# A routed expert tail in four groups of one batch each, with scatters two in flight

## What was changed

The tail has four groups of one batch each (4 x 64 = 256 blocks in place of 64 + 96 + 64 = 224). The offsets and places of batch b are worked out at step 6 of the eight that follow the batch; counting across the two batches of a group, and the copy of the first one's ranks, are gone. A scatter of choice k waits for the scatter of choice k of the tile before; until now both of a tile waited for both of the tile two before. The gathers of the last group may run four tiles ahead of the adds, those of the other groups two, as before. ScalarE adds the mean back to tiles 16 to 47 at products 40 to 55 and to the last 16 at 72 to 79.

```diff
-TAIL = ((0, TPB), (TPB, 2 * TPB), (3 * TPB, TPB))
+TAIL = tuple((b * TPB, TPB) for b in range(B))
 BLOCKS = [2 * tiles + E1 for _, tiles in TAIL]
...
-    NB, NX, NY, NS_, NO = 4, 4, 2, 2, 2
+    NB, NX, NY, NS_ = 4, 4, 2, 4
...
-    sent = [mem.sem(f"sent{s}") for s in range(NO)]
+    sent = [mem.sem(f"sent{k}") for k in range(2)]
...
-                    if t >= NO:
-                        pool.wait_ge(sent[t % NO], 32 * (t // NO))
                     for k in range(2):
+                        if t:
+                            pool.wait_ge(sent[k], 16 * t)
                         g_.indirect_dma_start(out=keep["xg"][g], out_offset=bass.IndirectOffsetOnAxis(ap=dest[:, k, t:t + 1], axis=0),
-                                              in_=X[:, t, :], in_offset=None).then_inc(sent[t % NO], 16)
+                                              in_=X[:, t, :], in_offset=None).then_inc(sent[k], 16)
             for g, (t0, tiles) in enumerate(TAIL):
                 quads = (base[g] + BLOCKS[g]) // NB
+                ahead = 2 if g < len(TAIL) - 1 else NS_
                 for k in range(NY):
                     pool.wait_ge(y_out[k], 16 * len(range(k, quads, NY)))
                 for t in range(t0, t0 + tiles):
-                    if t >= NS_:
-                        pool.wait_ge(added, t - NS_ + 1)
+                    if t >= ahead:
+                        pool.wait_ge(added, t - ahead + 1)
...
-                if p == 14:
-                    offsets(0)
-                    places(0)
-                if p == 17:
-                    name(0)
-                    weights(0)
-                if p == 22:
-                    keep_rank(1)
-                if p == 23:
-                    weights(1)
-                if p == 30:
-                    offsets(1)
-                    places(1)
-            places(2)
+                if b >= 0 and x == 6:
+                    offsets(b)
+                    places(b)
+                if p in (17, 25):
+                    name(p // 8 - 2)
+                    weights(p // 8 - 2)
             norms(3)
             scaled(3)
-            name(1)
+            name(2)
             first(3)
             second(3)
             count(3)
             less(3)
-            offsets(2)
+            offsets(3)
             places(3)
-            name(2)
+            name(3)
             weights(2)
             weights(3)
...
-                if 36 <= j < 60:
-                    restore(16 + 2 * (j - 36))
-                    restore(16 + 2 * (j - 36) + 1)
+                if 40 <= j < 56:
+                    restore(16 + 2 * (j - 40))
+                    restore(16 + 2 * (j - 40) + 1)
+                if 72 <= j < 80:
+                    restore(48 + 2 * (j - 72))
+                    restore(48 + 2 * (j - 72) + 1)
...
-                if n == 13:
-                    rank(0)
-                if n == 16:
-                    turn_which(0)
-                if n == 21:
-                    rank(1)
-                if n == 29:
-                    rank(2)
-            turn_which(1)
+                if n in (13, 21, 29):
+                    rank(n // 8 - 1)
+                if n in (16, 24, 32):
+                    turn_which(n // 8 - 2)
```

More of the change, by code:

```diff
@@ L1875, in tail @@
     group_of = [g for g, n in enumerate(BLOCKS) for _ in range(n)]
-    batch_group = [next(g for g, (t0, tiles) in enumerate(TAIL) if t0 <= b * TPB < t0 + tiles) for b in range(B)]
-    last_batch = [(t0 + tiles) // TPB - 1 for t0, tiles in TAIL]
     NQ = ALL // NB
@@ L1902, in tail @@
     nb, sa, sb_ = (mem.sb(n, [P, E1]) for n in ("nb", "sa", "sb"))
-    kept = mem.sb("kept", [P, TPB, E1])
     off, low, wcol = mem.sb("off", [P, E1]), mem.sb("low", [P, E1]), mem.sb("wcol", [P, 1])
@@ L1944, in wait_sent @@
         t0, tiles = TAIL[g]
-        for s in range(NO):
-            eng.wait_ge(sent[s], 32 * len(range(s, t0 + tiles, NO)))
+        for k in range(2):
+            eng.wait_ge(sent[k], 16 * (t0 + tiles))
     with nc.Block() as block:
@@ L2081, in count @@
                     a = c
-                if b * TPB != TAIL[batch_group[b]][0]:
-                    v.tensor_tensor(A(Inc[u]), A(Inc[u]), per(Inc[1 - u][:, TPB - 1, :]), ALU.add)
-                    dve.drain()
                 dve.drain().then_inc(masks_ready, 1)
@@ L2103, in weights @@
                 dve.drain()
-            def keep_rank(b):
-                dve.wait_ge(ranked, b + 1)
-                v.tensor_copy(A(kept), pRk[:, :].rearrange("p (t e) -> p t e", e=E1)).then_inc(rank_taken, 1)
             def offsets(g):
-                dve.wait_ge(ranked, last_batch[g] + 1)
+                dve.wait_ge(ranked, g + 1)
                 v.tensor_scalar(nbi[:, :], pC[:, 0:E1], float(P - 1), None, ALU.add)
@@ L2133, in places @@
                 u = b % 2
[L2134 to L2137, removed]
+                v.tensor_tensor(A(t1), pRk[:, :].rearrange("p (t e) -> p t e", e=E1), per(off[:, :]), ALU.add).then_inc(rank_taken, 1)
                 dve.drain()
@@ L2329, in rank @@
                     pe.wait_ge(rank_taken, b)
-                if b == last_batch[batch_group[b]]:
-                    mm(pC[:, 0:E1], onesb[:, :], Inc[b % 2][:, TPB - 1, :], start=True, stop=True)
+                mm(pC[:, 0:E1], onesb[:, :], Inc[b % 2][:, TPB - 1, :], start=True, stop=True)
                 mm(pRk[:, :], notb[:, :], Mb[b % 2][:, :, :].rearrange("p t e -> p (t e)"), start=True, stop=False)
@@ L2397, in _ @@
                 if j == 16:
-                    turn_which(2)
+                    turn_which(3)
 def build(nc, io):
```

## The computation

```python
x = x + _L1_ffn_ref(_layernorm(x, axis=-1), router_w, expert_weights)

def _L1_ffn_ref(x, router_w, expert_weights):      # B=4, E=32, T=8192 tokens, H=D=256
    logits = jnp.einsum('bsh,eh->bse', x, router_w)
    rw = jax.nn.softmax(logits, axis=-1).reshape(T, E)
    x_flat = x.reshape(T, H)
    vals, idx = jax.lax.top_k(rw, 2)
    w_masked = jnp.zeros_like(rw).at[jnp.arange(T)[:, None], idx].set(vals)
    def body(acc, we):
        w_e, W_e = we
        return (acc + x_flat * w_e[:, None] @ W_e, None)
    out_flat, _ = jax.lax.scan(body, jnp.zeros((T, H)), (w_masked.T, expert_weights))
    return out_flat.reshape(B, S, H)
```

## The kernel as it stood

| | |
|---|---|
| median of 3 runs | 2875.06 us (2873.23 to 2875.27) |
| the profiled execution: its own time, its span | 2878.36 us, 2876.6 us |
| mean granted TensorE clock | 0.931 |
| busy over the span: PE, ACT, DVE, GpSimd | 85%, 62%, 55%, 25% |
| first and last expert product (L2361) | starts 2489.6, ends 2788.2 us |
| scatters of batch 0 (L2008), first and last issue | 2406.25, 2458.52 us |
| offsets and places of batch 0 on VectorE (L2111 to L2158) | 2397.02 to 2405.95 us |
| last gather issued; last add ends | 2869.26; 2873.3 us |
| scatter, issue to landing, median | 3.4 us |
| load of a quad, store of a quad, issue to landing, median | 5.2, 3.5 us |

### Profiler output for the unedited kernel

One profiled execution on the slowest core, in us unless ns is written; L12 is line 12 of the kernel. 1 busy time (PEld: TensorE's weight loads), 2 busy tenths in 40 slices (PEclk: granted clock), 3 DMA queues, 4 the chain that ended last, 5 costly groups with the idle time before them and its releaser, 6 DMA issues. The chain is left out here.

```text
span 2876.6 us, 63232 instructions
## 1 busy us (share of the span) xinstructions
PE 2435.6 (85%) x24666; PEld 1402.6 (49%) x24666; DVE 1570.9 (55%) x2607; ACT 1796.0 (62%) x2682; POOL 732.2 (25%) x1006
## 2 busy tenths in 40 slices
PE   6888888886688889857999999999999977869970
PEld 3555555453577656532333333333333356757750
DVE  5767768577775567645445554544555338610123
ACT  3443535343564435437999999999999943446430
POOL 2203021120000046731121212112121103465355
PEclk9999999998899899978999999999999988889995
DMA  7800000001100024464755667665667334568784
GB/s 257 267 30 1 1 1 1 1 1 23 24 1 1 1 63 152 151 135 94 119 101 102 131 120 117 121 114 104 106 129 123 54 91 149 201 237 276 264 283 146
DMA packets 251996, 308.83 MB, mean 107 GB/s; under 512 B 100544, under 2 KB 180160, under 8 KB 251584
## 3 DMA queue, kind: packets, MB, share of 16 engines
q1 hardware_dynamic: 237344, 269.49, 39.6%
q0 software_dynamic: 12288, 33.57, 3.6%
q10 hardware_dynamic: 2080, 1.84, 0.2%
HBM read 157.23 MB, written 147.59 MB: 106 GB/s over the span
## 5 line engine op out<-in xcount | busy, mean ns | idle before, releaser
L1790 ACT ACTIVATE at_PT<-at_pS 128x1024 f32<-128x1024 f32 (+2 forms) x1152 | 1002.5, 1244 | 14.6 <-PE at_pS L1817 14.6
L1648 POOL TENSOR_SCALAR_AFFINE_SELECT at_PT<-at_PT 128x256 f32<-128x256 f32 (+1 forms) x384 | 194.7, 516 | 828.8 <-ACT at_PT L1790 828.5
L1817 PE MATMUL at_pS<-hd_QT,hd_KT 99*32 99x512 bf16 (+3 forms) x5120 | 319.2, 351 | 6.6 <-DVE at_QT L1762 5.1
L1817 PE MATMUL at_pS<-at_QT,at_KT 99*32 99x512 bf16 (+3 forms) x5120 | 314.2, 349 | 3.4 <-issue 1.4
L1738 DVE COPY at_OT<-at_pO 128x512 f32<-128x512 f32 x64 | 44.3, 691 | 481.8 <-PE at_pO L1835 477.2
L1835 PE MATMUL at_pO<-at_PT,at_V 128*32 128x512 f32 (+3 forms) x2560 | 287.5, 530 | 5.7 <-issue 5.4
L1835 PE MATMUL at_pO<-at_PT,hd_V 128*32 128x512 f32 (+3 forms) x2560 | 290.7, 529 | 0.5 <-issue 0.5
L1817 PEld LDWEIGHTS at_pS<-hd_QT,hd_KT 99*32 99x32 bf16 x5120 | 113.4, 95 | 263.0 <-ACT at_PT L1790 169.1
L1817 PEld LDWEIGHTS at_pS<-at_QT,at_KT 99*32 99x32 bf16 x5120 | 112.2, 95 | 260.3 <-ACT at_PT L1790 168.8
L2361 PE MATMUL tl_bank<-tl_W,tl_xT 128*128 x896 | 225.6, 392 | 13.7 <-issue 12.8
L451 ACT ACTIVATE la_ft<-la_ft 128x1024 f32<-128x1024 f32 x128 | 135.1, 1056 | 161.4 <-DVE la_ft L274 161.2
(11 more groups left out here) (353 smaller groups left out, 4091.1 us busy)
## 6 DMA issues: line engine op xcount, KB each, us to landing
tl_xin<-rows_in SPq DMA_DIRECT2D x56, 512.0 KB, 5.2
rows_out<-tl_yout SPq DMA_DIRECT2D x56, 512.0 KB, 3.5
score_terms<-at_parts SPq DMA_DIRECT2D x60, 384.0 KB, 5.7
rows_in<-la_zeros SPq DMA_DIRECT2D x8, 2048.0 KB, 7.8
rotated_qk<-qk_qkT SPq DMA_DIRECT2D x16, 1024.0 KB, 4.3
at_qk<-rotated_qk SPq DMA_DIRECT2D x60, 256.0 KB, 4.2
rows_in<-la_zeros SPq DMA_DIRECT2D x4, 3072.0 KB, 11.3
values<-qk_rv SPq DMA_DIRECT2D x64, 192.0 KB, 4.6
```

Of the source, the lines that this page charges most:

```text
L1648: nc.gpsimd.affine_select(out=d, in_=d, compare_op=ALU.is_ge, fill=0.0, base=0, pattern=of, channel_multiplier=-1).then_inc(masked, 1)
L1790: nc.scalar.activation(PT[u % 6][:, 0:banks, 0:width], pS[u % 3][:, 0:banks, 0:width], ACT.Exp, scale=HD ** -0.5).then_inc(exp_done, 1)
L1817: last = mm(pS[u % 3][r:r + 32, b, col:col + 512 - off], KT[par][0:KS, h, kb * P + r:kb * P + r + 32], QT[par][0:KS, h, c * 512 + off:(c + ...
```

## Forecast, written ahead of the run

In the last 390 us, TensorE's expert products come first and GpSimd's gathers set the end: products end at 2802 to 2811, block stores 5 us later, then 51 us, a span near 2862 us; range 2849 to 2878.

## Measured

The edit cost 1.2% of the run time.

| | before | changed |
|---|---|---|
| median (lowest to highest), us | 2874.88 (2873.23 to 2875.5) | 2907.56 (2902.26 to 2913.18) |
| the profiled execution: its time, its span, us | 2878.36, 2876.6 | 2902.57, 2900.7 |
| mean granted TensorE clock | 0.931 | 0.934 |
| first product starts, last ends, us | 2489.6, 2788.2 | 2493.7, 2823.2 |
| scatter of tile 16 issued, first gather issued, us | 2482.0, 2632.0 | 2475.3, 2686.3 |

The changed kernel is slower: ratio 1.0115, 95% interval 1.0101 to 1.0129. The profiled execution has a span 24 us longer than that of before, the medians are 33 us apart; the changed kernel also varies more from run to run.

The account below looks back on a forecast made before the run.

Parts of the forecast that it names:

- the pace of the scatters: GpSimd's scatters in the tail: even at 3.6 us a tile, 48 tiles end near 2633, and no product waits for them.
- the other side: Scatters under load take 4.2 to 6.5 us, so 4.5 us a tile; kernel ends near 2889, slower; slower had chance 0.15.
- the sum: Tail: products and block stores end at 2807 to 2816, plus 51 us, a span near 2862, some 13 us less.
- gap of the products at 2560 us: TensorE, second group: products wait until 32 tiles are scattered; with the slow slice behind it, some 25 us lost before.
- the 24.8 us wait of the second group's gathers: GpSimd before the change: the second group's gathers start 24.8 us after GpSimd was ready for them.
- the 16 pairs more: TensorE's expert products in the tail: 32 blocks added, at 2.46 us a pair, 39 us more of products.
- the shorter way behind the last product: Tail's end, after block stores: last 16 tiles of gathers 40 us, output stores 5 us, last gather to end 6 us.
- the 5 us added for the output stores: Last 16 tiles of gathers: 5 us for the output stores beside them, on top of 40 us at issue pace.
- The gathers' own pace: GpSimd, gathers of three groups: 48 tiles at 3.3 us from 2633 end near 2795, just hidden.

## Looking back

### Why the change was slower, against a forecast of 13 us less

**The main cause.** The changed kernel takes 2907.56 us in place of 2874.88 because each scatter now waits for the one of the same choice of the tile before, so only two are in flight. The tiles of the last three batches go out at 4.4 us each in place of 3.1, the last is issued 54 us later, and GpSimd issues the first gather only after it. With the old waits put back alone, everything else of the change kept, the kernel takes 2867.33 us (0.9962 of the kernel before); with the new waits alone in the old kernel it takes 2920.28 us (1.014 of it). The new waits cost about 1.5% in four groups and 1.4% in three, 40 us and more; the rest of the change is a gain of 0.4%, 11 us, close to the 13 us forecast for the whole.

**The step that failed** is the pace of the scatters: the forecast put 3.6 us a tile and their end near 2633 us, close to where it was before. It gives no source for 3.6 us. The trace of before has a median of 3.4 us from issue to landing, so 3.6 leaves next to nothing for the way from a landing to the next issue. That way is 0.75 us, and with it and landings of 3.65 us on average the pace was 4.4 us. The forecast also started the count at 2460 us; but batch 0's 16 tiles wait by the same rule and took 70.4 us from first issue to last in place of 52.3, so batch 1 began at 2475. 15 us of late start and 38 us of pace are the 53 us between 2633 and 2686.

**The strongest way to the other side was the one that came.** The forecast priced two in flight at 4.5 us a tile if the scatters took as long as those in the chain of waits of before, with scatters ending at 2677 us and a time near 2889 us (its own terms add up to 2886), and gave all slower outcomes 0.15 together. Two pieces of that chain, start and us to landing:

```profile
2508.93 6.45 DMA rows_in<-all_X,all_dest
2519.91 4.24 DMA rows_in<-all_X,all_dest
```

The price came close in part by luck: those are the long ones of a chain, the landings of the changed kernel averaged 3.65 us, and the 0.75 us from landing to issue made up for what they were shorter. Two errors cancelled.

**What the sum had right.** The products start at 2493.7 us (forecast 2495), 4 us later than before. The gap of the products at 2560 us is gone, and so is the 24.8 us wait of the second group's gathers. With four scatters in flight the last product ends at 2809.7 us (forecast 2802 to 2811), the gather of tile 48 goes out at 2813.7, and the span is 2860.9 us (forecast near 2862). So the 16 pairs more, 39 us of products, are more than paid by the gap that is gone and by the shorter way behind the last product (51 us in place of 88). Part of that match is chance: the 5 us added for the output stores did not come with four tiles ahead (the last 16 tiles took 39.9 us), and the products ended near the late end of what was forecast.

**What it left out.** ScalarE waits for a group's scatters before it adds the mean back, and the forecast took no such wait. In the changed kernel there are two, 7.2 and 13.8 us, which hold the products up, so the last ends at 2823 us. They did not set the time: from 2686 us on the gathers never waited over 2.5 us for stored blocks. The gathers' own pace, 168 us for three groups of 16 tiles, was 3.5 us a tile in place of the forecast 3.3, another 10 us.

**The books from before to after,** by the traces: scatters of batch 1 start 7 us earlier; 48 tiles cost 61 us more; the wait for blocks is 22 us shorter; the last 16 tiles of gathers take 39.3 in place of 44.8 us, 5.5 less; the other gathers 2 less. That is +24 us, the difference of the spans.

**What stays open.** The medians differ by 33 us and the profiled spans by 24: the profiled execution of before (2878.36 us) is slower than its median, that of the changed kernel (2902.57 us) faster. Why the runs of a kernel spread by up to 12 us was not looked into. That the new waits cost the time is shown; that it is the number in flight, and not the pairing by choice, is read from the chain, as no kernel with waits by choice and four in flight was run. Why the last gathers lose 8 to 10 us with two tiles ahead, and not the 3 to 5 expected, was not taken apart either.

### What to carry to other kernels

Where one queue issues a long row of small indirect transfers, price the wait rule by its cycle: the time to land under the load of that stretch, plus the time to the next issue (0.75 us here), divided by the tiles that may overlap. The landings of a chain add up, so their mean belongs in that sum; a median can stand for it only where the two are close, as here (3.65 and 3.76 us). Before a change thins out what is in flight, ask what stands behind the last transfer on the same engine: here the gathers did, and a row of transfers that had 34 us of slack with four in flight set the end with two.

### What the runs showed of the hardware

With the DMA engines 23% busy and no product running, a scatter of 128 rows of 1 KB landed 2.38 to 2.40 us after its issue, each time that the trace between 2556 and 2602 us has a landing. Beside the loads and stores of the products (DMA share 0.78 to 0.87 in most stretches) it took 2.4 to 5.6 us in the last three batches of the changed kernel, 3.65 us on average. A scatter that waited for a landing went out 0.75 us after it in both stretches. GpSimd's issue itself had a median of 0.96 us, and where it waited for nothing there were 0.30 us between two, loaded or not; in the kernel before, a stretch held by the issues alone took 2.53 us for the two scatters of a tile.
